# First stage: where each node's edges end, found from sorted targets by rank and compares instead of one-hot counting; last edge pass: eight tiles looked up by matmul instead of six

## The chip, the cores and the metric

One Trainium2 chip (trn2), one core of it. The metric is the device time of one execution in microseconds (us).

## What is computed

A graph has 3125 nodes with 64 features (x), one value a node (node_vec) and 103125 directed edges (src, dst), sorted by dst; every node has a loop edge. Four layers run one after the other, each added to x and normalised:

```python
# layer 0: row, col = src, dst
cdiff = jnp.abs(curvature[row] - curvature[col])[:, None]
msg = x[col] * jax.nn.sigmoid(cdiff * W_curv[:, 0] + b_curv)
mean = segment_sum(msg, row) / jnp.maximum(cnt, 1.0)          # then linear, gelu
# layer 1: mean of edge_attr_64 over src, an MLP on [x, mean, u]
# layer 2, five times
amax, amean = segment_max(x[src], dst), segment_sum(x[src], dst) / jnp.maximum(deg, 1.0)
h = silu(layer_norm(concatenate([amax, amean]) @ wl.T + bl + x @ wr.T, g, b) + h_res)
# layer 3, the last edge pass
msg = jax.nn.relu(x[src] + edge_attr @ W_edge + b_edge)
h = x + segment_sum(msg, dst)                                  # then two linear maps, batch norm
```

## The kernel before

The edges are laid out as 128 partitions of T = 810 edges, in 30 chunks of TC = 27 tiles; a tile is one edge on each partition. Node b * 25 + a is row b of block a: NB = 125 rows, NA = 25 blocks. Each stage is a block in which the engines run their own programs, ordered by semaphores. A stage begins when all engines have ended the one before.

Layer 0 needs x at the target of each edge. As the edges are sorted by target, a node's row is put at the place of its first edge in first_rows, and a scan in the next stage carries it on over the node's other edges.

**The first stage** (tile names prep_) makes what the later ones need. SyncE (SP) loads the inputs, writes 30 pieces of zeros into first_rows in DRAM (one row of 65 numbers for every edge place) and stores xc, that is x with node_vec as a 65th column, as xc_rows. VectorE (DVE) splits src and dst into block and row numbers. The degree of each node is counted: for every chunk VectorE makes two one-hots (L611: 27 x 125, L614: 27 x 25), and 27 matmuls (L668) add up their products in PSUM. A running sum gives the place of each node's first edge, first_row, and its last. GpSimd (POOL) then writes each node's row of xc at first_row in first_rows, by 25 indirect DMAs (L552). Ahead of that it fills five tables with zeros (L543) and gathers head, the row for the first edge of each partition (L547), which waits for all of xc_rows.

**The passes over the edges** of layer 2 (tiles sage_, five times) and layer 3 (tiles last_) fetch h[src] for each chunk in two ways. TC - PICKED tiles are gathered by POOL, one indirect DMA of 128 rows each (L238). The others are looked up on TensorE (PE): for each of 25 blocks VectorE compares the sources with the block's node numbers (make_hots, L260), and matmuls with the three bf16 parts of h pick the rows. The sage pass looks up 10 tiles in the form called lift: the parts are the weights, the compares stream, and two halves of the tiles land on the upper and lower 64 partitions; then VectorE copies the sums (L304, L306) and five transposes (stand, L316) turn them back. The last pass looks up PICKED_LAST = 6 tiles in the form called pick (L271: compares as weights, 192 columns streaming), and VectorE adds up the three parts (L1789). After block MIDDLE = 8, TensorE multiplies the edge attributes with W_edge (L1842 for the looked-up tiles, L1845 for the gathered ones), which needs the message of the chunk before to be out of PSUM:

```python
pe.wait_ge(e_loaded[k], g * 16 + 16)
pe.wait_ge(source_rows.used[1 - k], g + (L * (NCH // 2) + 1 + k))
```

The message (VectorE, L1796) adds gathered rows and edge products; ScalarE (ACT) turns it with a relu into PSUM in two halves, and VectorE scans each half (L1804). VectorE's order in a chunk is written by hand: compares 0 to 4 of the next chunk, the three-part sum, compares 5 to 9, the message, 10 to 13, first scan, 14 to 18, second scan, 19 to 24. The compares lie in a ring of 10.

## Time and profile before

| | |
|---|---|
| time, median of 3 runs | 6714.62 us (6712.58 to 6726.57) |
| the profiled execution | 6723.77 us, its span 6722.0 us |
| TensorE busy | 5639.8 us (84%) |
| VectorE busy | 5393.2 us (80%) |
| GpSimd busy | 4703.3 us (70%) |
| ScalarE busy | 2761.8 us (41%) |
| mean granted TensorE clock | 0.891 of full speed |

The profile is one execution. Its times count from the start of the span. A busy share is an average over stages with different limits, so a stage is read in its own stretch: the first stage ends at 216 us, the last edge pass runs from 5788 to 6604 us. In a row of the timeline, "x27" is the number of instructions merged and the bracket tells the idle time before and what ended it; "PEclk" is the granted clock as a share of 2.4 GHz, so 0.50 is 1.2 GHz.

### The profile page before, as it was taken

The numbers are of one execution on the slowest core, as the hardware profiler recorded it, in microseconds if no ns is written. First come the engines' busy times: TensorE is split into PE (matmuls) and PEld (weight loads), VectorE is DVE, ScalarE is ACT, GpSimd is POOL, SyncE is SP. The second block draws the span as 40 slices with busy tenths as digits, with TensorE's granted clock in tenths as the row PEclk, the third lists the DMA queues.
The fourth block names the chain that finished last, engine by engine and source line by source line (L and its number), as shares of the span: only waits on it lengthen the run. The fifth ranks groups of instructions, "written<-read, shape, count | busy, mean of one in ns | idle before, by whom it ended". The sixth has DMA issues, their size and how long they took to land. (4 is left out here: it accounts for less than half of the span.)

```text
span 6722.0 us, 163921 instructions
## 1 busy us (share of the span) xinstructions
PE 5639.8 (84%) x62976; PEld 4460.8 (66%) x62976; DVE 5393.2 (80%) x10292; ACT 2761.8 (41%) x2184; POOL 4703.3 (70%) x3971
## 2 busy tenths in 40 slices
PE   5488888888389997999889997999889996688985
PEld 5344445454377775777667775777667775688884
DVE  8687878776389996999789996999889996666663
ACT  0233333332145553555545553555545553233331
POOL 4488888888067775777667775777667774477772
PEclk9788888888599997999889997999989997788775
DMA  6465666564323332333323332333323332122221
GB/s 236 89 105 91 105 92 102 93 101 55 76 89 115 123 115 76 115 123 115 111 80 123 115 120 71 120 118 116 117 77 119 114 124 73 40 80 75 77 80 27
DMA packets 402565, 670.85 MB, mean 100 GB/s; under 512 B 205931, under 2 KB 283926, under 8 KB 381381
## 3 DMA queue, kind: packets, MB, share of 16 engines
q0 software_dynamic: 194912, 162.56, 15.6%
q1 hardware_dynamic: 181102, 209.58, 11.9%
q10 hardware_dynamic: 26382, 296.81, 11.0%
q8 instruction: 63, 1.03, 0.1%
q14 instruction: 106, 0.87, 0.0%
HBM read 291.40 MB, written 377.22 MB: 99 GB/s over the span
## 5 line engine op out<-in xcount | busy, mean ns | idle before, releaser
L238 POOL DMA_INDIRECT sage_edges_got<-h_rows,all_index x2550 | 2606.4, 1022 | 1069.3 <-issue 1061.3
L284 PE MATMUL sage_edges_ps_feat<-sage_edges_hots,all_parts 125*64 125x320 bf16 x45000 | 3123.1, 300 | 192.6 <-DVE sage_edges_hots L260 183.7
L284 PEld LDWEIGHTS sage_edges_ps_feat<-sage_edges_hots,all_parts 125*64 125x64 bf16 x45000 | 2569.4, 110 | 728.2 <-DVE sage_edges_hots L260 269.3
L260 DVE TENSOR_SCALAR sage_edges_hots<-all_picked_src,all_node_id 125x1280 bf16<-125x1280 f16 x3750 | 1880.0, 565 | 118.5 <-PE sage_edges_ps_feat L284 58.9
L1139 POOL DMA_INDIRECT table<-scatter_sums,scatter_to_row x600 | 1230.9, 2051 | 247.1 <-issue 124.7
L1067 PE MATMUL scatter_ps_node<-scatter_sum_hots,scatter_row_parts 128*128 128x512 bf16 x3780 | 1019.6, 408 | 169.2 <-DVE scatter_sum_hots L866 169.2
L238 POOL DMA_INDIRECT last_edges_got<-h_rows,all_index x630 | 607.6, 964 | 320.5 <-issue 320.5
L1350 ACT ACTIVATE sage_edges_both<-sage_run_max 128x1728 f32<-128x1728 f32 x150 | 496.9, 3313 | 709.2 <-DVE sage_run_max L1382 709.2
L1067 PEld LDWEIGHTS scatter_ps_node<-scatter_sum_hots,scatter_row_parts 128*128 128x128 bf16 x3780 | 385.0, 104 | 525.9 <-DVE scatter_sum_hots L866 192.0
L1353 ACT ACTIVATE sage_edges_both<-sage_run_sum 128x1728 f32<-128x1728 f32 x150 | 496.3, 3309 | 503.5 <-DVE sage_run_sum L1382 503.5
L1382 DVE TENSOR_TENSOR_SCAN sage_run_sum<-sage_edges_mask_sum,sage_edges_ps_work 128x1792 f32<-128x1792 bf16 x150 | 583.0, 3887 | 5.1
L1382 DVE TENSOR_TENSOR_SCAN sage_run_max<-sage_edges_mask_max,sage_edges_ps_work 128x1792 f32<-128x1792 bf16 x150 | 583.0, 3886 | 5.2
L271 PE MATMUL last_edges_ps_pick<-all_parts,last_edges_hots 125*128 125x192 bf16 x4500 | 447.7, 269 | 71.6 <-DVE last_edges_msg L1789 44.6
L271 PEld LDWEIGHTS last_edges_ps_pick<-all_parts,last_edges_hots 125*128 125x128 bf16 x4500 | 426.7, 108 | 89.4 <-issue 51.0
L818 ACT ACTIVATE scatter_sums<-scatter_ps_mixed 128x129 f32<-128x129 f32 x600 | 167.4, 279 | 626.6 <-PE scatter_ps_mixed L1085 626.6
L260 DVE TENSOR_SCALAR last_edges_hots<-all_picked_src,all_node_id 125x768 bf16<-125x768 f16 x750 | 296.4, 433 | 144.3 <-PE last_edges_ps_pick L271 129.8
L1344 ACT ACTIVATE sage_edges_ps_work<-sage_edges_got 128x1088 f32<-128x1088 f32 x150 | 314.8, 2099 | 151.3 <-DMA sage_edges_got<-h_rows,all_index 151.3
L1085 PEld LDWEIGHTS scatter_ps_mixed<-scatter_rows,scatter_same 128*128 128x128 f32 x1200 | 258.0, 215 | 111.6 <-ACT scatter_sums L818 17.8
L1337 ACT ACTIVATE sage_edges_mask_max<-all_keep_big 128x1792 bf16 (+1 forms) x150 | 254.6, 1698 | 109.2 <-ACT sage_edges_both L1353 109.1
L866 DVE TENSOR_SCALAR scatter_sum_hots<-scatter_col_id,all_src_c 128x3072 bf16<-128x3072 f16 x210 | 224.8, 1070 | 91.4 <-PE scatter_ps_node L1067 84.6
L1085 PE MATMUL scatter_ps_mixed<-scatter_rows,scatter_same 128*128 128x129 f32 x1200 | 255.2, 298 | 0.0
L1339 ACT ACTIVATE sage_edges_mask_sum<-all_keep 128x1792 bf16 (+1 forms) x150 | 252.3, 1682 | 0.0
(347 smaller groups left out, 5028.3 us busy)
## 6 DMA issues: line engine op xcount, KB each, us to landing
scan_rows<-sage_edges_both ACTq DMA_DIRECT2D x150, 1728.0 KB
all_picked_src<-by_tile SPq DMA_DIRECT2D x180, 320.0 KB
sage_edges_got<-h_rows,all_index POOLq DMA_INDIRECT x2550
first_rows<-prep_zero SPq DMA_DIRECT2D x30, 877.5 KB
scatter_filled<-first_rows SPq DMA_DIRECT2D x30, 877.5 KB, 15.6
scatter_rows<-in_edge SPq DMA_DIRECT2D x30, 864.0 KB, 6.2
sum_rows<-last_edges_both ACTq DMA_DIRECT2D x30, 864.0 KB
scatter_tile_hi<-hi_by_tile SPq DMA_DIRECT2D x30, 843.8 KB
```

The source lines that it names most:

```text
L238: pool.indirect_dma_start(got[:, k, i, :], None, rows, bass.IndirectOffsetOnAxis(ap=index[:, k, i:i + 1], axis=0)).then_inc(self.gathered[ ...
L260: nc.vector.tensor_scalar(hots[:, (k * NA + a) % RING, :], tile_src[0:NB, k, PICKED - self.xt:PICKED, :].rearrange("b t e -> b (t e)"), no ...
L271: ins = nc.tensor.matmul(ps_pick[:, k % buffers, j // PAIR, j % PAIR * 3 * D:(j % PAIR + 1) * 3 * D], hots[:, (k * NA + a) % RING, j * P:( ...
L284: return nc.tensor.matmul(ps_feat[side * D:(side + 1) * D, q, 0:SPAN], parts[:, a, s, :], hots[:, (k * NA + a) % RING, at:at + SPAN], star ...
L1067: ins = nc.tensor.matmul(ps_node[:, p, :], row_parts[:, k, i, s, :], sum_hots[:, (k * SUMMED + i) % HOTS, p * 512:(p + 1) * 512], start=Fa ...
L1085: nc.tensor.matmul(ps_mixed[:, j % 2, BESIDE:BESIDE + RW], same[:, k, j, :], rows[:, k, j, :], start=True, stop=True).then_inc(summed, 1)
L1139: pool.indirect_dma_start(tables[at % NT], bass.IndirectOffsetOnAxis(ap=to_row[:, k, i:i + 1], axis=0), sums[:, k, i, :], None, compute_op ...
L1337: nc.scalar.activation(mm3, bc(keep_big[:, bass.ds(i, 1), :], [P, D, W1]), ACT.Copy).then_inc(masks, 1)
L1344: nc.scalar.activation(in3[:, :, 1:1 + source_rows.tp], got[:, k, :, :].rearrange("p t f -> p f t"), ACT.Copy).then_inc(source_rows.used[k ...
L1350: nc.scalar.activation(both[:, :, 0:D].rearrange("p t f -> p f t"), max3[:, :, 1:W1], ACT.Copy).then_inc(rows_ready, 1)
L1353: nc.scalar.activation(both[:, :, D:2 * D].rearrange("p t f -> p f t"), sum3[:, :, 1:W1], ACT.Copy).then_inc(rows_ready, 1)
L1382: v.tensor_tensor_scan(out[:], mask[:], turned, 0.0, keeps, joins).then_inc(scanned, 1)
```

## The change

First stage:
- The one-hots, their matmuls and the running sum go. Instead: for each node, count the partitions whose last target is at or below the node (reached, 25 matmuls of one column). That is the partition in which the node's edges end (near). dst_half, the targets as f16, is written to DRAM as dst_rows, and POOL gathers for each of the 25 blocks the row of 810 targets (near_rows). VectorE counts in each row the targets at or below the node (25 compares with a sum). near * 810 + that count is where the node's edges end; the node before gives the start.
- Two more iotas on POOL, one of 3125 columns; VectorE waits for all six.
- SP's order: dst, x and node_vec first, then src, its turned form, dst_rows, xc_rows, and only then the zeros, the copy of x into h, and by_tile and hi_by_tile.
- POOL's order: near rows, head, then the zeros of the tables, then the placements, which now have 128 rows instead of 125 (the extra ones go to places aside).

Last edge pass:
- PICKED_LAST goes from 6 to 8, so POOL gathers 19 tiles a chunk instead of 21, and compares have 1024 columns instead of 768.
- pick becomes lift_whole, hold_whole, stand_whole: 150 matmuls of 512 columns in one bank on two halves, one copy of 512 columns, four transposes. The edge products of the looked-up tiles are two f32 matmuls of 512 columns instead of six of 64.
- ScalarE's turn is split into gathered and looked-up tiles; the message has its own wait for it.

```diff
-PICKED_LAST = 6
+PICKED_LAST = 8
+SIDE_LAST = PICKED_LAST // 2
...
+    def lift_whole(self, pe, nc, ps_feat, hots, parts, c, k, middle):
+        pe.wait_ge(self.picked, c + 2)
         for a in range(NA):
             pe.wait_ge(self.hot_made, c * NA + (a + 1))
...
+            for s in range(3):
+                for side in range(2):
+                    at = side * SIDE_LAST * P
+                    ins = nc.tensor.matmul(ps_feat[side * D:(side + 1) * D, 0:SIDE_LAST * P], parts[:, a, s, :],
+                                           hots[:, (k * NA + a) % RING, at:at + SIDE_LAST * P],
+                                           start=(a == 0 and s == 0), stop=(a == NA - 1 and s == 2))
             ins.then_inc(self.hot_used, 1)
...
+    def hold_whole(self, dve, nc, ps_feat, feat, c):
+        dve.wait_ge(self.hot_used, c * NA + (NA + RING))
+        nc.vector.tensor_copy(feat[:], ps_feat[:, 0:SIDE_LAST * P]).then_inc(self.picked, 1)
+
+    def stand_whole(self, pe, nc, feat, ps_rows, ident, c):
+        pe.wait_ge(self.picked, c + 3)
+        pe.wait_ge(self.stood_read, c + 1)
+        for j in range(SIDE_LAST):
+            ins = nc.tensor.transpose(ps_rows[:, j * P:(j + 1) * P], feat[:, j * P:(j + 1) * P], ident[:])
+        ins.then_inc(self.stood, 1)
...
+                    sp.wait_ge(asked, REACHED)
+                    sp.dma_start(dst_rows, dst_half[:]).then_inc(dst_put, 16)
+                    sp.wait_ge(xc_ready, 2)
+                    move(sp, nodes(xc_rows[0:N, :]), xc[0:NB, :, :].rearrange("b a d -> b (a d)"), xc_stored)
                     for i in range(30):
                         sp.dma_start(first_flat[:, i * (FZ // 2):(i + 1) * (FZ // 2)],
                                      zero[:, 0:FZ // 2]).then_inc(zeros_stored, 16)
                     sp.dma_start(h_rows[N:N + 1, :], zero[0:1, 0:D]).then_inc(zeros_stored, 16)
                     sp.dma_start(xc_rows[N:N + 1, :], zero[0:1, 0:D + 1]).then_inc(xc_stored, 16)
-                    sp.wait_ge(xc_ready, 2)
-                    move(sp, nodes(xc_rows[0:N, :]), xc[:].rearrange("b a d -> b (a d)"), xc_stored)
+                    move(sp, h[:].rearrange("b a d -> b (a d)"), nodes(t["x"]), x_loaded)
+                    sp.wait_ge(x_loaded, 80)
...
+                    nc.gpsimd.iota(col_node[:], [[1, NA], [NA, NB]], base=0, channel_multiplier=0).then_inc(iota_done, 1)
+                    nc.gpsimd.iota(aside_i[:], [[P, NA]], base=EP, channel_multiplier=1).then_inc(iota_done, 1)
+                    pool.wait_ge(dst_put, 16)
+                    pool.wait_ge(asked, NEAR)
+                    for i, (a0, a1) in enumerate(NEAR_GROUPS):
+                        for a in range(a0, a1):
+                            pool.indirect_dma_start(near_rows[:, a, :], None, dst_rows,
+                                                    bass.IndirectOffsetOnAxis(ap=near[:, a:a + 1], axis=0)
+                                                    ).then_inc(near_got[i], 16)
...
+                    v.tensor_scalar(reached[:], col_node[:], dst_f[:, T - 1:T], None, ALU.is_ge).then_inc(asked, 1)
...
-                    with dve.Fori(0, NCH // 2) as g:
-                        for k in range(2):
-                            dve.wait_ge(hot_used, g * 2 + (k + 1))
-                            v.tensor_tensor(hot_hi[:, k, :, :], bc(count_h[:].unsqueeze(1), [P, TC, NB]),
...
+                    for i, (a0, a1) in enumerate(NEAR_GROUPS):
+                        dve.wait_ge(near_got[i], 16 * (a1 - a0))
+                        for a in range(a0, a1):
+                            ins = v.tensor_scalar(near_rows[0:NB, a, :], near_rows[0:NB, a, :], node_id[:, a:a + 1], 0.0,
+                                                  ALU.is_le, ALU.add, accum_out=upto[:, a:a + 1])
+                    link(ins)
+                    link(v.scalar_tensor_tensor(out=end_f[:], in0=near_f[:], scalar=float(T), in1=upto[:], op0=ALU.mult,
+                                                op1=ALU.add))
...
+                                    for side in range(2):
+                                        at = source_rows.tp + side * SIDE_LAST
+                                        nc.tensor.matmul(ps_feat[side * D:(side + 1) * D, 0:SIDE_LAST * P], w_edge[:],
+                                                         attr[:, k, at:at + SIDE_LAST, :].rearrange("k t e -> k (t e)"),
+                                                         start=False, stop=False)
```

## Rows read from the trace of the kernel before

**Rows 1.** Windows: length, busy us (instructions) per engine, PEclk, DMA share, GB/s.

```profile
60.00:80.00 20.00, 14.58 (x130) 14.17 (x131) 20.00 (x10) 0.00 (x0) 0.00 (x0) 1.00 1.01 411
5710.00:5720.00 10.00, 10.00 (x25) 7.58 (x23) 3.91 (x7) 0.00 (x0) 0.00 (x0) 0.50 0.00 0
5780.00:6600.00 820.00, 714.85 (x6120) 690.88 (x6120) 518.07 (x935) 250.54 (x150) 607.55 (x630) 0.80 0.28 74
```

**Rows 2.** Timeline of the first stage: start, length, engine, line, work.

```profile
0.86 0.23 POOL L535 IOTA prep_grid<- 128x128 int32 x1 [0.40 <-ACTq L498]
1.45 2.89 POOL L540 MEMSET prep_zero<- 128x3354 f32 x1
...
5.43 72.39 SPq L513 DMA_DIRECT2D first_rows<-prep_zero  x30
...
16.86 1.82 DVE L569 COPY prep_xc<-prep_x 125x1600 f32<-125x1600 f32 x1 [11.89 <-DMA all_h<-in_x]
...
103.71 66.22 POOL L547 DMA_INDIRECT prep_head<-xc_rows,prep_ends_i  x1 [96.19 <-DMA xc_rows<-prep_xc]
```

**Rows 3.** Grouped lines, 0 to 500 us: busy us, mean ns, idle before.

```profile
L611 DVE TENSOR_TENSOR prep_hot_hi<-all_count_h,prep_dst_hi 128x3375 bf16<-128x3375 bf16 x30 | 110.2, 3673 | 0.3 <-DVE all_carry_mask L605 0.3
L668 PE MATMUL prep_ps_deg<-prep_hot_lo,prep_hot_hi 128*125 128x25 bf16 x810 | 91.7, 263 | 43.4 <-DVE prep_hot_lo L614 43.4
...
L614 DVE TENSOR_TENSOR prep_hot_lo<-all_count_h,prep_dst_lo 128x675 bf16<-128x675 bf16 x30 | 25.8, 860 | 0.0
```

**Rows 4.** Timeline, first and last placement, the next stage's start.

```profile
175.86 1.24 POOL L552 DMA_INDIRECT first_rows<-prep_xc,prep_first_row  x1 [5.93 <-DVE prep_first_row L633]
...
211.50 1.18 POOL L552 DMA_INDIRECT first_rows<-prep_xc,prep_first_row  x1 [0.30 <-issue]
...
216.35 1.28 ACT L791 ACT_TABLE_LOAD   x1 [216.35 <-PEq L498]
```

**Rows 5.** DMA queues, 4 to 30 us: packets, MB, share of 16 engines.

```profile
q0 software_dynamic: 640, 7.73, 70.9%
q1 hardware_dynamic: 675, 2.20, 29.4%
```

**Rows 6.** Grouped lines in the last pass, 5900 to 6436 us.

```profile
L238 POOL DMA_INDIRECT last_edges_got<-h_rows,all_index x423 | 408.1, 965 | 128.9 <-issue 128.9
...
L260 DVE TENSOR_SCALAR last_edges_hots<-all_picked_src,all_node_id 125x768 bf16<-125x768 f16 x503 | 198.5, 433 | 87.7 <-PE last_edges_ps_pick L271 77.3 <-issue 1.1
...
L1796 DVE TENSOR_TENSOR last_edges_msg<-last_edges_got,last_edges_ps_edge 128x1344 f32<-128x1344 f32 x20 | 31.1, 1554 | 55.5 <-DMA last_edges_got<-h_rows,all_index 55.5
```

**Rows 7.** The gathers' line: ns min/median/max, first and last start.

```profile
L238 POOL DMA_INDIRECT last_edges_got<-h_rows,all_index x630: 940/944/1135, 5787.9 to 6586.2; - x158
```

**Rows 8.** TensorE's timeline in the last pass, two chunks without a wait.

```profile
5821.72 8.48 PE L1845 MATMUL last_edges_ps_edge<-last_edges_w_edge,all_attr 11*128 11x64 f32 x42
5830.13 10.97 PE L271 MATMUL last_edges_ps_pick<-all_parts,last_edges_hots 125*128 125x192 bf16 x96
...
6239.78 4.63 PE L271 MATMUL last_edges_ps_pick<-all_parts,last_edges_hots 125*128 125x192 bf16 x54 [1.54 <-DVE last_edges_msg L1789]
6244.41 1.55 PE L1842 MATMUL last_edges_ps_pick<-last_edges_w_edge,all_attr 11*128 11x64 f32 x12
6245.80 6.12 PE L1845 MATMUL last_edges_ps_edge<-last_edges_w_edge,all_attr 11*128 11x64 f32 x42
6251.85 10.06 PE L271 MATMUL last_edges_ps_pick<-all_parts,last_edges_hots 125*128 125x192 bf16 x96
```

**Rows 9.** Timeline of the sage pass: copy, transposes, lifts.

```profile
2727.61 0.49 DVE L304 COPY sage_edges_feat<-sage_edges_ps_feat 128x320 f32<-128x320 f32 x1
...
2728.16 0.95 PE L316 MATMUL sage_edges_ps_work<-all_ident,sage_edges_feat 128*128 128x128 f32 x5 [0.18 <-DVE sage_edges_feat L304]
...
2729.22 15.68 PE L284 MATMUL sage_edges_ps_feat<-sage_edges_hots,all_parts 125*64 125x320 bf16 x228
```

**Rows 10.** TensorE's timeline, f32 matmuls of 256 columns.

```profile
5700.55 19.84 PE L127 MATMUL mlp_ps_out<-mlp_w_in,mlp_heldA 64*125 64x256 f32 x50 [0.63 <-ACT mlp_heldA L138]
```

More of the change, by code:

```diff
@@ L54 @@
 SPAN = HALVED * P // 2
[L55 to L57 removed]
+PICKED_LAST = 8
+SIDE_LAST = PICKED_LAST // 2
+assert PICKED % 2 == PICKED_LAST % 2 == 0 and SPAN <= 512 and SIDE_LAST * P <= 512
 RING = 10
@@ L402, in program @@
     xc_rows = nc.dram_tensor("xc_rows", [N + 1, D + 1], F32).ap()
-    first_rows = nc.dram_tensor("first_rows", [EP + NB, D + 1], F32).ap()
+    first_rows = nc.dram_tensor("first_rows", [EP + P * NA, D + 1], F32).ap()
+    dst_rows = nc.dram_tensor("dst_rows", [P, T], F16).ap()
     tables = [nc.dram_tensor(f"table{i}", [TROWS, RW], F32).ap() for i in range(NT + 1)]
@@ L413, in program @@
         ident = sb("ident", [P, P])
-        later = sb("later", [P, P])
+        next_one = sb("next_one", [P, P])
         earlier = sb("earlier", [P, P])
@@ L451, in program @@
             dst_f = sb("dst_f", [P, T])
-            dst_hi = sb("dst_hi", [P, T], BF16)
-            dst_lo = sb("dst_lo", [P, T], BF16)
+            dst_half = sb("dst_half", [P, T], F16)
+            col_node = sb("col_node", [P, NA, NB], I32)
+            reached = sb("reached", [P, NA, NB], BF16)
+            one = sb("one", [P, 1], BF16)
+            near = sb("near", [P, NA], I32)
+            aside_i = sb("aside_i", [P, NA], I32)
+            aside = sb("aside", [P, NA])
+            near_f = sb("near_f", [NB, NA])
+            near_rows = sb("near_rows", [P, NA, T], F16)
+            upto = sb("upto", [NB, NA])
             work = sb("work", [P, T])
@@ L565, in _ @@
                     v.tensor_copy(node_id[:], node_i[:])
+                    v.memset(one[:], 1.0)
+                    v.memset(near[:], 0)
+                    v.tensor_copy(aside[:], aside_i[:])
+                    link(v.memset(xc[:], 0.0))
                     link(v.memset(zero_h[:], 0.0))
-                    dve.wait_ge(x_loaded, 80)
-                    v.tensor_copy(xc[:, :, 0:D], x0[:]).then_inc(xc_ready, 1)
-                    v.tensor_copy(xc[:, :, D], curv[:]).then_inc(xc_ready, 1)
+                    dve.wait_ge(loaded, 16)
+                    link(v.tensor_copy(dst_f[:], ends_i[:, 1, :]))
+                    link(v.tensor_scalar(dst_half[:], dst_f[:], float(CENTRE), None, ALU.subtract))
+                    v.tensor_scalar(reached[:], col_node[:], dst_f[:, T - 1:T], None, ALU.is_ge).then_inc(asked, 1)
+                    dve.wait_ge(x_loaded, 48)
+                    v.tensor_copy(xc[0:NB, :, 0:D], x0[:]).then_inc(xc_ready, 1)
+                    v.tensor_copy(xc[0:NB, :, D], curv[:]).then_inc(xc_ready, 1)
+                    dve.wait_ge(answered, BLOCKS)
+                    link(v.tensor_copy(near_f[:], ps_deg[0:NB, 0:NA]))
+                    v.tensor_copy(near[0:NB, :], near_f[:]).then_inc(asked, 1)
                     link(v.tensor_copy(curv_part[:, 0, :], curv[:]))
@@ L657, in _ @@
                     pe.wait_ge(chain, 1)
-                    nc.tensor.matmul(ps_deg[0:NB, 0:NA], zero_h[:, 0:NB], zero_h[:, 0:NA], start=True, stop=False,
-                                     skip_group_check=True)
+                    pe.wait_ge(asked, REACHED)
+                    for a in range(NA):
+                        ins = nc.tensor.matmul(ps_deg[0:NB, a:a + 1], reached[:, a, :], one[:], start=True, stop=True)
+                    ins.then_inc(answered, 1)
                     pe.wait_ge(asked, CONT)
```

138 lines of the change are left out of this document (54 added, 84 removed).

## Prediction

> **What bounds the kernel now.** Two stretches are touched, so two have to be read: the first stage (called prep in the tile names) and the last pass over the edges. The short title of the change names the first alone, but the diff changes both.
>
> I read the prep stage by its timeline. The zero fill of first_rows is issued from 5.43 on, and the fill, the table zeros and the copy to xc_rows keep the DMA engines full until POOL is released at 103.71 [rows 2]. At the same time VectorE makes one-hots: 110 us of the wide kind and 26 us of the narrow kind [rows 3]. POOL's one gather of head, issued at 103.71, takes 66.2 us and ends at 169.9, as that run of two-input compares ends [rows 2]. Only then come the degrees, first_row, and at 175.86 the first of 25 placements into first_rows, 1.48 us apart; the next stage starts at 216.35 [rows 4]. So the end of the stage is set by count, then placement. The zeros are done 72 us before the placement starts, and they are what comes next if the count goes.
>
> The last edge pass I read by its grouped lines and TensorE's timeline. POOL issues a gather every (408.1 + 128.9) / 423 = 1.27 us without a gap, 21 to a chunk: 26.7 us [rows 6]. TensorE is close behind. In a chunk in which it did not wait for the message it needs 1.54 + 4.63 + 1.39 + 6.05 + 10.06 = 23.7 us [rows 8]. The granted clock is 0.80 over the pass [rows 1]: it alternates between 2.4 and 1.2 GHz, and falls in the sparse edge products.
>
> **Prep, part by part.** Removed: the 30 rounds of one-hots and their 810 matmuls [rows 3]. Added ahead of everything: two iotas, for which VectorE now waits. 3125 columns cost between 2.7 us (the memset's 2.89 us for 3354) and 5.6 us (0.23 us per 128 columns) [rows 2]; I take 3.5, so VectorE starts at 8. Its constants, with the zeroing of xc, take some 3 us; dst_f, dst_half and reached are 810, 810 and 3125 elements, at most 1.14 ns each by the copy of 1600 elements in 1.82 us [rows 2], say 3.5 us in all: 14.5. The 25 matmuls of one column (0.11 us each, as 91.7 us for 810 [rows 3]) run beside the two xc copies. The zeros are behind dst_rows and xc_rows on SP's queue, so they start at about 18 instead of 5.4. The inputs have landed by then, since nothing competes.
>
> The fill, by the shapes: the zeros are 27.0 MB, xc_rows 0.8 MB, the 25 gathers of 128 rows of 1620 bytes 5.2 MB, together 32.9 MB, which at 411 GB/s [rows 1] take 80 us: 98. Before, 38.4 MB (zeros 27.0, tables 8.6, inputs 2.9) from 4 on would end at 97.6 by that rate and POOL was released at 103.71, 6 us later. With those 6 us, and 3 for the gathers' small packets, the last write to xc_rows, which is queued behind all zeros, lands at 107 (101 to 116). POOL waits for it, gathers head (1.2 us), issues the five table fills (3 us, from the 0.58 us each that such an issue took) and places from 111.5 on, 64 us sooner than now. The table fills (21 us at 411 GB/s) and the copy to h run under the placements; if POOL could not issue behind the table fills, placing would start at 132.
>
> What the zeros hide: the gathers of near rows. POOL alone needs 25 x 1.27 = 32 us [rows 6]. But the DMA engines share: in the first 26 us POOL's queue put through 640 packets and SP's 675 [rows 5], one for one. So each of the 200 gather packets of an engine waits for one zero packet of 7 KB (0.27 us at 25.7 GB/s) and needs 0.06 itself: 67 us, from 18 to 85. Then twelve compares of 810 elements are left. An upper bound is the narrow one-hot's 0.86 us for 675 elements, so 1.03 and an accumulator read of 0.1; the lower is the f16 compare's 0.43 [rows 3, 6]. That is 5 to 14 us, and the scalar ends 3 more: first_row at 93 to 102, behind 111.5. Without the cover of the zeros this would be on the path. What could hold POOL is VectorE: head took 66 us beside the one-hots [rows 2]. The compares here have one input, and beside such compares in the last pass a gather takes 965 ns, hardly more than the median of 944 [rows 6, 7]; if each of the first 13 held POOL for its 1.1 us, first_row would be at 116 and the gain 5 us less. The Trainium skill, GPSIMD Engine Reference, section Specifications, says that POOL's SBUF interfaces are shared with VectorE's instructions of two SBUF inputs or in a two-port mode, which speaks against the compares too; by it alone the gain would be those 5 us smaller, by the row nothing.
>
> The placements: 25 x 1.48 = 37 us with 125 rows [rows 4], 32 if with 128 rows they go as the gathers [rows 6]. I take 34: 3 saved. Prep: 64 + 3 = 67 us less (range 45 to 78).
>
> **The last pass.** Two gathers fewer make POOL's part 19 x 1.27 = 24.1 us. TensorE's part becomes, per chunk:
> - Hold and stand. VectorE copies 512 columns from PSUM, 0.49 x 512/320 = 0.78 at most, then four transposes, 0.95 x 4/5 = 0.76, with the gaps 1.6 us, for 1.54 now [rows 8, 9].
> - Lifts. 228 matmuls of 320 columns took 15.68 us, 69 ns each, two column halves side by side [rows 9]. At 512 columns that is 0.110, six to a node block 0.66: nine blocks 5.9 us (4.63 now), sixteen 10.5 us (96 x 4.63/54 = 8.2 now).
> - The edge products for the lifted tiles: two matmuls of 512 columns in f32. 256 columns took 19.84/50 = 0.40 us a record at half clock [rows 1, 10], so 512 take about 0.43 at full clock, four records 1.7 us in sequence and 0.85 side by side; I take 1.3, for 1.39 now.
> - The other edge products with the sixteen blocks. In the 11 of 30 chunks without a wait for the message these two pieces sum to 16.2 to 19.5 us, mean 16.9 [rows 8]. Less the 8.2 at full pace, 8.7 are edge products and slow clock. Two tiles fewer are four records, 0.5 us. New: 8.7 - 0.5 + 10.5 = 18.7.
>
> Sum 1.6 + 5.9 + 1.3 + 18.7 = 27.5 us, more than POOL's 24.1 and also than the 26.7 of now. TensorE becomes the bound, and of the 2.6 us a chunk that POOL saves nothing arrives. VectorE covers: five compares (at most 0.58 each, 0.433 x 1024/768) and the message (at most 1.55) [rows 6] end 5.3 us after the copy starts, and TensorE asks for the message after 7.5. ScalarE's split copies lie behind the message, and the second scan is over before block 19 is needed. Cost: 30 x 0.8 = 24 us. Range per chunk: 26.0 (side by side, all chunks as 16.2) to 30.4 (1.7 us, all chunks as 19.5), that is -20 to +110.
>
> **The sum.** The profiled execution took 6723.8 us for its span of 6722.0, 9.2 above the median of 6714.6. 6722.0 - 67 + 24 = 6679.0 of span, 6680.8 of time, and less 9.2 for the median: 6672.
>
> **Rivals.**
> 1. TensorE's clock stays up in the last pass, since it no longer stalls and the wide products keep it busy, or the wide products overlap. Chunks then take 24.1 to 26.0: 20 to 77 us less, in all 6571 to 6628. For it speaks that the lifts of the other pass run at full pace throughout [rows 9]; against it, that the 38 narrow f32 records, in which the clock falls, stay. Chance 0.16.
> 2. Prep gives less: POOL cannot issue behind the table fills, or the near rows come after the zeros. Placing starts up to 21 us later: 6680 to 6695. Chance 0.1.
> 3. Slower than before: the slow clock lasts through the edge products and into the lifts in every chunk. It decides from 28.9 us a chunk on (67/30 = 2.2 above 26.7), and at 30.4 the kernel takes 6714.6 - 67 + 111 = 6759. One chunk without a wait had 19.45 us in these pieces [rows 8]; few had. Chance 0.05.
> 4. The first stage gains nothing: the count was not what it waited for. Then 6739. The waiting of POOL for first_row speaks against it [rows 4]. Chance 0.02.
>
> **The numbers.** The forecast has 0.6; its own range is 6645 to 6705; the remaining 0.07 is loss of both kinds at a smaller size. The range that holds 8 in 10 takes in the near part of rival 1 and all of rival 2: 6615 to 6703. A change below 0.2%, 13 us, can hardly be told from none by a measurement of this kernel; faster by more 0.89, within it 0.05, slower 0.06.
>
> **What will show it.** Placements starting near 111 with POOL released by xc_rows, not by first_row; a near-row gather stretched far past 1 us or landing late; the next stage at 149. In the last pass POOL's gathers in groups with gaps, the message no longer awaited, chunks of 27.5 us, sixteen blocks of lifts in 11 to 13 us and a clock near 0.8. Wrong would be a placement that waits for VectorE, or chunks near 24.

## The result and the profile after

The changed kernel takes 6618.35 us (median of 4 runs, 6607.51 to 6625.88). The kernel before took 6719.66 us beside it (median of 4, 6712.58 to 6726.57). The ratio is 0.9851, 95% interval 0.9838 to 0.9864: 101 us faster. The prediction said 6672 us, 43 below the 6714.62 us that it started from, with a range of 6615 to 6703. The sign and the range hold. The size does not: the gain is more than twice the forecast.

The profiled execution took 6619.77 us for a span of 6618.0, where the one of before had 6722.0. Of the 104.0 us between the spans, the first stage gave 78.2 (the next stage starts at 138.16, it was 216.35) and the last pass 17.4 (from its first lookup on TensorE to the start of the next stage 814.5 us before, 797.1 after). The other 8.4 lie in stages that were not edited. Profiled executions of kernels with the same code there reach the last pass up to 15 us apart (first wide edge product at 5704.76 to 5720.00, two executions of the changed kernel at 5712.41 and 5720.00), so I read nothing into these.

Windows of the changed kernel, columns as in [rows 1]:

```profile
60.00:80.00 20.00, 0.91 (x3) 0.82 (x4) 15.98 (x48) 0.00 (x0) 0.00 (x0) 1.00 1.01 417
5700.00:6500.00 800.00, 758.03 (x5880) 431.38 (x5880) 530.88 (x932) 242.04 (x210) 567.97 (x570) 0.88 0.28 74
```

In the first row the DMA engines are as full as they were [rows 1] with 417 GB/s, but TensorE does next to nothing and POOL nothing: the stretch holds the zero fill, the compares and the few small steps of VectorE from them to first_row. In the second, the granted clock over the last pass is 0.88, it was 0.80, and TensorE is busy 758 of 800 us.

Timeline of the first stage, which answers to [rows 2 and 4]:

```profile
7.26 0.23 DVE L591 TENSOR_SCALAR all_ident<-prep_grid 128x128 f32<-128x128 int32 x1 [7.26 <-POOL prep_aside_i L565]
...
15.81 61.00 SPq L536 DMA_DIRECT2D first_rows<-prep_zero  x30
...
17.43 1.69 POOL L570 DMA_INDIRECT prep_near_rows<-dst_rows,prep_near  x1 [10.20 <-DVE prep_near L613]
...
43.73 1.06 DVE L652 TENSOR_SCALAR_CACHE_REDUCE prep_near_rows<-prep_near_rows,all_node_id 125x810 f16<-125x810 f16 x1 [14.38 <-DMA prep_near_rows<-dst_rows,prep_near]
...
48.64 0.95 POOL L570 DMA_INDIRECT prep_near_rows<-dst_rows,prep_near  x1 [0.30 <-issue]
...
62.22 1.06 DVE L652 TENSOR_SCALAR_CACHE_REDUCE prep_near_rows<-prep_near_rows,all_node_id 125x810 f16<-125x810 f16 x1 [5.70 <-DMA prep_near_rows<-dst_rows,prep_near]
...
76.46 0.18 DVE L667 TENSOR_TENSOR prep_first_row<-prep_nwork,prep_aside 125x25 int32<-125x25 f32 x1
...
97.94 0.94 POOL L574 DMA_INDIRECT prep_head<-xc_rows,prep_ends_i  x1 [48.35 <-DMA xc_rows<-prep_zero]
98.88 2.74 POOL L578 DMA_DIRECT2D table<-prep_zero  x5
101.93 1.02 POOL L583 DMA_INDIRECT first_rows<-prep_xc,prep_first_row  x1 [0.30 <-issue]
...
132.31 0.96 POOL L583 DMA_INDIRECT first_rows<-prep_xc,prep_first_row  x1 [0.30 <-issue]
...
138.16 1.28 ACT L818 ACT_TABLE_LOAD   x1 [138.16 <-PEq L519]
```

The chain can be read off the brackets. VectorE's first_row is ready at 76.6. POOL has been idle for 48.35 us and is released at 97.94 by the last write to xc_rows, which is queued behind all zeros. The placements follow without a wait, one every 1.27 us where it was 1.48. Of what set the stage before (count, then placement) only the placement is left, and the zero fill has taken the place of the count.

TensorE's timeline in the last pass, two chunks, which answers to [rows 8]:

```profile
5999.77 5.09 PE L1880 MATMUL last_edges_ps_edge<-last_edges_w_edge,all_attr 11*128 11x64 f32 x37
6004.79 13.05 PE L275 MATMUL last_edges_ps_feat<-last_edges_hots,all_parts 125*64 125x512 bf16 x96
6018.63 0.66 PE L291 MATMUL last_edges_ps_rows<-all_ident,last_edges_feat 128*128 128x128 f32 x4 [0.79 <-DVE last_edges_feat L284]
6019.22 6.02 PE L275 MATMUL last_edges_ps_feat<-last_edges_hots,all_parts 125*64 125x512 bf16 x54
6025.17 1.07 PE L1876 MATMUL last_edges_ps_feat<-all_attr,last_edges_w_edge 11*64 11x512 f32 x4
6026.17 4.57 PE L1880 MATMUL last_edges_ps_edge<-last_edges_w_edge,all_attr 11*128 11x64 f32 x38
6030.68 12.06 PE L275 MATMUL last_edges_ps_feat<-last_edges_hots,all_parts 125*64 125x512 bf16 x96
```

And the grouped lines of the last pass, 5900 to 6400 us, which answer to [rows 6]:

```profile
L241 POOL DMA_INDIRECT last_edges_got<-h_rows,all_index x370 | 366.5, 990 | 134.1 <-issue 109.1 <-DMA all_picked_src<-by_tile 25.0
L263 DVE TENSOR_SCALAR last_edges_hots<-all_picked_src,all_node_id 125x1024 bf16<-125x1024 f16 x480 | 219.4, 493 | 108.0 <-PE last_edges_ps_feat L275 103.1
L1829 DVE TENSOR_TENSOR last_edges_msg<-last_edges_got,last_edges_ps_edge 128x1216 f32<-128x1216 f32 x19 | 26.8, 1410 | 0.0
```

TensorE has one wait left in a chunk, the 0.8 us for the copy of the feature rows. A chunk, from one wide edge product (L1876) to the next, is 25.96 us (5739.02 to 6465.83 in 28 cycles); before, from L1842 to the next, it was 26.56 (5820.34 to 6564.12). The message now waits for nothing (0.0, it was 55.5 for the gathers), and POOL shows gaps that are not its own issue: TensorE is the bound, as forecast, but at 26.0 and not at 27.5 us.

### The profile page after: what moved, and what is told of

The parts are those of the page before. It is cut to its first block and busy times, and to the rows that moved or that the text cites. A ratio compares the mean times of both kernels' runs of the same rounds, so it can differ in the third digit from the quotient of the medians.

```text
span 6618.0 us, 161892 instructions
## 1 busy us (share of the span) xinstructions
PE 5575.5 (84%) x61949; PEld 4101.6 (62%) x61949; DVE 5301.5 (80%) x10283; ACT 2754.8 (42%) x2244; POOL 4612.0 (70%) x3938
## 5 line engine op out<-in xcount | busy, mean ns | idle before, releaser
L1094 PE MATMUL scatter_ps_node<-scatter_sum_hots,scatter_row_parts 128*128 128x512 bf16 x3780 | 1006.2, 404 | 180.3 <-DVE scatter_sum_hots L893 179.8
L241 POOL DMA_INDIRECT last_edges_got<-h_rows,all_index x570 | 568.0, 996 | 324.5 <-issue 298.2
L275 PE MATMUL last_edges_ps_feat<-last_edges_hots,all_parts 125*64 125x512 bf16 x4500 | 565.2, 416 | 27.2 <-DVE last_edges_hots L263 27.1
L263 DVE TENSOR_SCALAR last_edges_hots<-all_picked_src,all_node_id 125x1024 bf16<-125x1024 f16 x750 | 341.4, 491 | 171.6 <-PE last_edges_ps_feat L275 164.0
L275 PEld LDWEIGHTS last_edges_ps_feat<-last_edges_hots,all_parts 125*64 125x64 bf16 x4500 | 269.2, 120 | 302.7 <-issue 67.2
## 6 DMA issues: line engine op xcount, KB each, us to landing
scatter_filled<-first_rows SPq DMA_DIRECT2D x30, 877.5 KB, 15.8
```

What stands on the lines that cost most here:

```text
L241: pool.indirect_dma_start(got[:, k, i, :], None, rows, bass.IndirectOffsetOnAxis(ap=index[:, k, i:i + 1], axis=0)).then_inc(self.gathered[ ...
L263: nc.vector.tensor_scalar(hots[:, (k * NA + a) % RING, :], tile_src[0:NB, k, PICKED - self.xt:PICKED, :].rearrange("b t e -> b (t e)"), no ...
L275: ins = nc.tensor.matmul(ps_feat[side * D:(side + 1) * D, 0:SIDE_LAST * P], parts[:, a, s, :], hots[:, (k * NA + a) % RING, at:at + SIDE_L ...
L1094: ins = nc.tensor.matmul(ps_node[:, p, :], row_parts[:, k, i, s, :], sum_hots[:, (k * SUMMED + i) % HOTS, p * 512:(p + 1) * 512], start=Fa ...
```

## The experiments

A chunk's length is measured the same way in each: start of the edge products that go into the lifted tiles, from the second chunk to the last, over 28. Each kernel has 4 or more runs, and its ratio is to the runs of before on its own chip (medians 6725.7, 6719.13, 6718.4 and 6721.38 us in the four sets). "Full pace" is the time that the same instructions take at a clock of 2.4 GHz.

**Each part alone.** The first kernel has only the hunks of the first stage, the second only those of the last pass:

```diff
 prep_only
-                    with dve.Fori(0, NCH // 2) as g:      (count by one-hots)
+                    for i, (a0, a1) in enumerate(NEAR_GROUPS):
 last_only
-PICKED_LAST = 6
+PICKED_LAST = 8
-    def pick(...)
+    def lift_whole(...), hold_whole(...), stand_whole(...)
```

> Only the first stage is changed, the last pass is as before. Theory A (the two parts add up; in the trace of after the next stage starts at 138.2 us instead of 216.4): 78 us less than before, ratio about 0.988, next stage at 138, chunks of the last pass 26.8 us with POOL's gathers without a gap. Theory B (the two parts help one another, for example through the addresses of the buffers or the tables' place in the queues): less than 65 or more than 92 us.

> Only the last pass is changed (8 lifted tiles, feature-major). Theory A (the parts add; the pass took 797 us in after where it took 814 before): 15 to 25 us less than before, ratio 0.996 to 0.998, chunks of 26.0 us, TensorE the engine that has no gaps, next stage after the first at 216. Theory B (my forecast of the pass, 27.5 us per chunk, with the first stage's rest somewhere else): 24 us more than before, ratio 1.0036.

Measured: the first stage alone 6636.0 us, ratio 0.9873 (0.9856 to 0.9890), 85 us less by the ratio (90 by the medians), next stage at 137.97. The last pass alone 6711.36 us, ratio 0.9975 (0.9966 to 0.9985), 17 us less by the ratio (14 by the medians), with 25.95 us per chunk and the next stage at 215.93. By the ratios 85 + 17 = 102, and both together gave 0.9851, 100 us. The parts add, and theory A holds for both. My forecast for the pass, 24 us more, is refuted without the first stage having any hand in it.

**The form without the fewer gathers.** 

```diff
-PICKED_LAST = 8
+PICKED_LAST = 6
```

> As after, but the last pass lifts 6 tiles in the new form and gathers 21. Theory A (in the new form TensorE needs far less for 6 tiles, about 22 us per chunk, so POOL's 21 x 1.27 = 26.7 us bounds the chunk as before): chunks of 26.7 us, 17 to 24 us above after, POOL's gathers without a gap. Theory B (the form and not the number of gathers is what made the pass shorter: the wait for the message on TensorE was the cost): chunks of 26.0 us or less, no difference from after within 6 us.

Measured: 6636.24 us, ratio 0.9866 (0.9849 to 0.9882), chunks of 26.65 us. POOL is back at 21 gathers, each 1.27 us after the last and only "issue" between them, and the pass is as long as in the kernel with the first stage alone changed (6636.0 us, chunks of 26.65). So with 21 gathers the new form saves nothing; what helps is that POOL has two gathers fewer. Theory A holds. (What the form is worth where TensorE bounds the pass, the last two runs below show: with six tiles each and no wait for the message, chunks of 23.08 us against 23.89. The old form with eight tiles was not run.) Where TensorE waits for the message again, the clock is lower too (grouped lines, 5900 to 6400 us, of this kernel, and under them the edge products of the changed one):

```profile
L1880 PE MATMUL last_edges_ps_edge<-last_edges_w_edge,all_attr 11*128 11x64 f32 x782 | 149.9, 378 | 0.0
L1876 PE MATMUL last_edges_ps_feat<-all_attr,last_edges_w_edge 11*64 11x384 f32 x72 | 17.9, 579 | 36.3 <-DVE last_edges_msg L1829 36.2
```

```profile
L1880 PE MATMUL last_edges_ps_edge<-last_edges_w_edge,all_attr 11*128 11x64 f32 x731 | 95.4, 290 | 0.0
```

A narrow record takes 378 ns in the mean against 290, and the granted clock is 0.79 (5800 to 6400 us) against 0.89. Whether the waits or the narrower lifts do this, this run can't tell; the last two runs below take the waits away.

**Products spread among the lifts.** After node block 8 and each of the fifteen after it, two or four of the 38 narrow records (one or two tiles), in sixteen groups:

```diff
-                                    for j in range(source_rows.tp):
+                                    n, tp = NA - 1 - MIDDLE, source_rows.tp
+                                    b = a - MIDDLE
+                                    for j in range(-(-b * tp // n), -(-(b + 1) * tp // n) if b < n else tp):
```

> As after, but the 38 narrow f32 edge products of a chunk no longer stand in one block after node block 8: two or three are issued after each of the blocks 8 to 24, between the dense bf16 lifts. Theory A (the slow clock in the pass comes from the one unbroken stretch of sparse f32 products, and its cost of 2.6 us per chunk goes when they are mixed with dense lifts): TensorE needs about 23.4 us at full pace, POOL's 24.1 us becomes the bound, chunks of 24.3 us, 45 to 52 us less than after (6566 to 6575), granted clock of the pass above 0.95. Theory B (the clock depends on the mean activity of the pass, wherever the products stand, or each change between f32 and bf16 products costs a drain of the array of about 0.1 us, 32 per chunk): chunks of 26 us or more, no gain or up to 90 us more than after.

Measured: 6653.17 us, ratio 0.9897 (0.9881 to 0.9914), chunks of 27.16 us: slower than the changed kernel. Both theories were half right. The clock is up through the whole pass:

```profile
5800.00:6400.00 600.00, 581.80 (x4332) 287.38 (x4332) 381.53 (x688) 180.77 (x155) 431.03 (x427) 1.00 0.28 73
```

But each group costs time at both of its ends. TensorE's timeline of this kernel (the ends of matmuls are modelled in the profile, so I count from start to start):

```profile
6015.21 0.84 PE L275 MATMUL last_edges_ps_feat<-last_edges_hots,all_parts 125*64 125x512 bf16 x6
6015.97 0.43 PE L1883 MATMUL last_edges_ps_edge<-last_edges_w_edge,all_attr 11*128 11x64 f32 x2
6016.33 0.84 PE L275 MATMUL last_edges_ps_feat<-last_edges_hots,all_parts 125*64 125x512 bf16 x6
```

A round of six lifts and two records takes 1.12 us (6015.21 to 6016.33). At full pace six lifts are 0.66 (5.95/54 each, from the changed kernel's row) and two records 0.23 (the shortest block of 38 took 4.45 us): 0.23 to 0.24 us are lost per round, and fifteen more rounds than in the changed kernel make 3.6. TensorE's own time at full pace is 1.4 for hold and stand, 5.95 for nine blocks of lifts, 1.0 for the wide products and 15.0 for the rest, together 23.4 us; 23.4 + 3.6 = 27.0, close to the 27.16 that was measured. The Trainium skill, TensorEngine Tiling (Array Packing), section Tiling Modes, says that a change of tiling mode, other than a change of tile, drains the array. The lifts use 64 columns of it and the narrow products all 128, so the rule fits these 0.24 us; no run here separates it from the change of type between bf16 and f32.

**Fewer and longer groups.** Four groups of 8 or 10 records behind blocks 8, 12, 16 and 20, and two of 18 and 20 behind blocks 8 and 16 (a tile is two records; the expectations give the mean, and speak of 17 groups where the spread kernel has sixteen). The changed kernel ran again beside them:

```diff
+                                    b, off = divmod(a - MIDDLE, 4)
+                                    for j in range(b * tp // 4, (b + 1) * tp // 4 if off == 0 and b < 4 else 0):
```

> The changed kernel itself, on the chip and in the hour of the three beside it: about 0.985 of before (101 us less), chunks of the last pass 26.0 us. It is what the three others are set against.

> As after, but the 38 narrow f32 edge products of a chunk go in four groups of 9 or 10 behind node blocks 8, 12, 16 and 20. Theory A (the run with 17 groups showed the clock at 1.00 and 0.24 us for each time the products come between lifts; groups of 10 are short enough to keep the clock up): TensorE needs 23.4 + 3 x 0.24 = 24.1 us, POOL's 24.1 us is as long, chunks of 24.3 to 24.6 us, 40 to 50 us less than after (about 6572 us), granted clock of the pass above 0.95. Theory B (the clock falls with groups this long too): chunks of 26.0 to 26.7 us, 0 to 20 us more than after.

> As four_groups with two groups of 19 behind node blocks 8 and 16. Theory A (a group of 19, 2.2 us at full pace, still keeps the clock up): TensorE 23.6 us, POOL's 24.1 us is the bound, chunks of 24.3 us, 45 to 52 us less than after, clock above 0.95. Theory B (it falls in every group): chunks of 26 us or more with a clock of 0.8 to 0.9, no less than after.

Measured: the changed kernel again 6619.96 us, ratio 0.9843 (0.9827 to 0.9860), chunks of 25.95. Four groups: 6600.93 us, ratio 0.9820 (0.9800 to 0.9839), chunks of 25.45, clock 0.97. Two groups: 6635.15 us, ratio 0.9870 (0.9853 to 0.9886), chunks of 26.53, clock 0.89. Two groups are refuted as a cure: the clock is no higher than in the changed kernel, one round more is paid, and the chunk is 0.6 us longer. Four groups gain 19 us by the medians, but not the 40 to 50 of theory A, though the clock is up: TensorE waits for the message again (15.3 us in 5800 to 6400), for POOL now takes 1.35 us from one gather to the next, where it took 1.29 in the changed kernel and 1.27 before. Its row, and a stretch of this kernel's timeline (VectorE and POOL):

```profile
L241 POOL DMA_INDIRECT last_edges_got<-h_rows,all_index x372 | 388.1, 1043 | 113.4 <-issue 113.4
```

```profile
6014.23 0.94 POOL L241 DMA_INDIRECT last_edges_got<-h_rows,all_index  x1 [0.30 <-issue]
...
6014.87 4.59 DVE L263 TENSOR_SCALAR last_edges_hots<-all_picked_src,all_node_id 125x1024 bf16<-125x1024 f16 x11
6015.48 1.25 POOL L241 DMA_INDIRECT last_edges_got<-h_rows,all_index  x1 [0.30 <-issue]
6017.03 2.07 POOL L241 DMA_INDIRECT last_edges_got<-h_rows,all_index  x1 [0.30 <-issue]
6019.40 0.95 POOL L241 DMA_INDIRECT last_edges_got<-h_rows,all_index  x1 [0.30 <-issue]
```

Beside a train of eleven compares without a pause, two gathers take 1.25 and 2.07 us, but 0.94 as it begins and 0.95 as it ends. The whole stretch says the same: of its 372 gathers (5900 to 6400 us) 162 had no compare beside them, though 72 of these ran beside a scan, the message or a copy, and none took more than 0.95 us; the 210 with a compare beside them took 1.12 in the mean. The prediction had put the cost of compares to POOL at nothing. The compares with a running sum of the first stage do cost nothing: the gathers beside them take 0.94 to 0.95 us (48.64 in the timeline above). The Trainium skill, GPSIMD Engine Reference, section Specifications, says that POOL's SBUF interfaces are shared with VectorE's instructions in a two-port mode or with two SBUF inputs. By this rule compares with one input hold POOL if they run in such a mode; the lengthened gathers fit that for the plain compares, but no run here shows in which mode VectorE works.

**Who bounds the pass.** Two of POOL's 19 gathers left out (their two tiles of edges get zeros for the source rows), once in the changed kernel and once in the one with four groups:

```diff
-                for i in range(self.tp):
+                for i in range(self.sent):          # source_rows.sent = source_rows.tp - 2
...
-                        dve.wait_ge(e_zeroed, 1)
+                        v.memset(got[:, :, source_rows.sent:source_rows.tp, :], 0.0).then_inc(e_zeroed, 1)
+                        dve.wait_ge(e_zeroed, 2)
```

> As after, but POOL leaves out 2 of its 19 gathers in each chunk of the last pass (two tiles of edges get zeros for their source rows, so this part of the computation is left out). Theory A (TensorE bounds the pass, POOL's 24.1 us lies beside its 26.0): POOL's 17 x 1.27 = 21.6 us change nothing, chunks of 26.0 us, within 8 us of after. Theory B (POOL still sets the pace through the message): chunks 2 us shorter, 60 to 75 us less than after.

> As four_groups, but POOL leaves out 2 of its 19 gathers in each chunk of the last pass (two tiles of edges get zeros for their source rows, so this part of the computation is left out). Theory A (with the clock up POOL bounds the pass, where in after it did not): chunks go from 25.4 to TensorE's 24.1 to 24.4 us, 27 to 40 us less than four_groups, and TensorE no longer waits for the message. Theory B (something else holds the chunk at 25.4, such as VectorE's compares or the slow clock): less than 8 us of change.

Measured: in the changed kernel 6620.88 us, ratio 0.9848 (0.9831 to 0.9864), chunks of 26.07: no change against 6619.96, so POOL isn't its bound. With four groups 6562.83 us, ratio 0.9768 (0.9752 to 0.9784), chunks of 24.07: 38 us less than 6600.93, so there POOL is. 24.07 is also TensorE's own sum, 23.4 + 3 x 0.24 = 24.1 us, to within a tenth, and the granted clock is at its upper level throughout, with the order of TensorE's instructions that had 0.97 when it waited for the message:

```profile
5800.00:6400.00 600.00, 579.35 (x4888) 329.38 (x4888) 429.55 (x774) 203.77 (x175) 434.16 (x428) 1.00 0.28 80
```

**Closer groups.** Four groups behind blocks 8, 10, 12 and 14, and three of 12 to 14 records behind 8, 11 and 14:

```diff
-                                    b, off = divmod(a - MIDDLE, 4)
+                                    b, off = divmod(a - MIDDLE, 2)
```

> As four_groups, but the four groups of edge products stand behind node blocks 8, 10, 12 and 14. Theory A (in four_groups the lifts run ahead of VectorE while it scans, VectorE then makes up to 11 compares of 1024 columns without a pause, and a gather of POOL's beside such a train takes 1.2 to 2.5 us instead of 0.94; products that stand closer give VectorE its time back): POOL's gathers mean below 1.00 us instead of 1.04, chunks of 24.4 to 25.0 us instead of 25.4, 10 to 30 us less than four_groups. Theory B (two blocks of lifts between groups are too little dense work, the clock falls as in after): chunks of 26 us, 15 to 25 us more than four_groups.

> As close_groups with three groups of 12 or 13 behind node blocks 8, 11 and 14. Theory A (groups of 13, 1.5 us, still keep the clock up, the trains of compares are shorter than in four_groups): TensorE 23.9 us, chunks of 24.4 to 25.0 us, clock above 0.95. Theory B (the clock falls between groups of 10 and of 19 already here): clock 0.85 to 0.92, chunks of 26.0 us or more.

Measured: close groups 6583.44 us, ratio 0.9799 (0.9783 to 0.9816), chunks of 25.29, clock 0.95, a gather at 1.02 us. Three close ones 6588.91 us, ratio 0.9805 (0.9788 to 0.9821), chunks of 25.06, clock 0.96, a gather at 1.01. Both beat the changed kernel, by 35 and 30 us (medians of 6618.35 and 6619.96; its ratios were 0.9851 and 0.9843, with intervals that begin at 0.9827, above theirs), and are the fastest kernels here whose computation is whole. By the chunks the pass itself gives 20 and 27 of these; the rest the chunks do not show. Between the two, and against four wide groups (0.9800 to 0.9839), the intervals overlap. The reason given for it holds only in part: the gathers' mean fell from 1.04 to 1.02 and not below 1.00, and the chunks of 25.3 us lie outside the 24.4 to 25.0 expected. What sets the chunk here is POOL: it has no wait but its own issue, its gathers follow one another every 1.33 and 1.32 us, and 19 of them make 25.2 and 25.0 us, the chunks to within 0.1. The row of the first (5800 to 6400 us):

```profile
L241 POOL DMA_INDIRECT last_edges_got<-h_rows,all_index x452 | 462.8, 1024 | 137.7 <-issue 137.7
```

**What the first stage hangs on.** POOL's five table fills ahead of the near gathers, where the kernel before had them:

```diff
+                    pool.wait_ge(const_done, 2)
+                    for i in range(NT):
+                        pool.dma_start(tables[i]..., zero[:]).then_inc(table_done[i], 16)
                     pool.wait_ge(dst_put, 16)
                     pool.wait_ge(asked, NEAR)
...                  (and no longer behind the gather of head)
```

> As after, but POOL issues the five table fills (8.6 MB) ahead of the near-row gathers, as the kernel before had them, and no longer behind the gather of head. Theory A (the bytes that go ahead of the last write to xc_rows set when POOL is released): 8.6 MB at 411 GB/s are 21 us, so POOL is released for head at 119 instead of 98 us, less the 2.7 us of issues that are then done: placements from 120 on, next stage at 156, 18 us more than after. Theory B (the placements wait for something else, VectorE's first_row or the queue of POOL): no more than 5 us.

Measured: 6629.58 us, ratio 0.9868 (0.9852 to 0.9885), some 10 us above the changed kernel. Its timeline:

```profile
89.41 0.19 DVE L667 TENSOR_TENSOR prep_first_row<-prep_nwork,prep_aside 125x25 int32<-125x25 f32 x1
...
112.87 0.95 POOL L578 DMA_INDIRECT prep_head<-xc_rows,prep_ends_i  x1 [58.34 <-DMA xc_rows<-prep_zero]
114.31 0.99 POOL L583 DMA_INDIRECT first_rows<-prep_xc,prep_first_row  x1 [0.49 <-issue]
...
150.54 1.28 ACT L818 ACT_TABLE_LOAD   x1 [150.54 <-PEq L519]
```

POOL is released at 112.87, 14.9 us later, and the next stage starts at 150.54, 12.4 later. Theory A is right in kind: bytes ahead of the last write to xc_rows move the stage, and 12.9 us of VectorE's lateness (89.4 for 76.5) does not show. Its size was 21 and 18 us; the fills are issued at 7.2 to 10.1, and from 9 to 18 us they keep DMA engines full that were busy for 0.11 to 0.75 of the time in the changed kernel, so that some 6 us of the 21 cost nothing.

**Waits or form.** The slow clock costs 2.6 us per chunk in the changed kernel, 4.6 in the kernel before and 5.0 in the one with six lifted tiles, where I take as its cost the time of the 42 (38) narrow records and 96 lifts above what they take at full pace. The last two runs leave out five of POOL's 21 gathers, in the old form and in the new one with six lifted tiles, so that TensorE's work is the same and its waits for the message are gone:

```diff
+            source_rows.sent = source_rows.tp - 5
```

> The kernel before, but POOL leaves out 5 of its 21 gathers in each chunk of the last pass (five tiles of edges get zeros for their source rows, so this part of the computation is left out). TensorE then never waits for the gathered rows, and its own time per chunk is left: 20.7 us at full pace and the slow clock. Theory A (the slow clock lasted 4.6 us per chunk, and 3.8 in the chunks without a wait, because of the waits in the pass): it falls to 2.7 us or less, chunks of 23.4 us or less, 90 us or more below before. Theory B (it belongs to the form of the work, lifts of 192 columns beside 42 products, and the waits have no hand in it): 3.8 to 4.6 us stay, chunks of 24.5 to 25.3 us, 35 to 60 us below before.

> As six_lifted (the new form with 6 lifted tiles), but POOL leaves out 5 of its 21 gathers in each chunk of the last pass (five tiles of edges get zeros for their source rows, so this part of the computation is left out). TensorE's own time at full pace is 19.4 us; in six_lifted the slow clock took 5.0 us per chunk. Theory A (the waits for the message make it long): 2.7 us or less are left, chunks of 22.1 us or less, POOL's 16 x 1.27 = 20.3 us beside it. Theory B (the form, with a larger share of sparse products in a chunk than with 8 lifted tiles, makes it long): 4 to 5 us stay, chunks of 23.4 to 24.4 us.

Measured: in the old form 6644.39 us, ratio 0.9890 (0.9874 to 0.9907), chunks of 23.89 us, slow clock 3.2 per chunk, where 4.6 were. In the new form with six tiles 6529.29 us, ratio 0.9712 (0.9696 to 0.9728), chunks of 23.08 us, slow clock 3.6 where 5.0 were. (The second has the new first stage as well, the first has not.) Both theories are half right. The waits took 1.4 us per chunk in either form; the rest stays when they are gone. The changed kernel has less of it, 2.6 for 3.6; its lifts have 512 columns for 384 and its chunk four narrow records fewer, and no run here separates the two. TensorE's timeline of the second:

```profile
6007.93 0.86 PE L1879 MATMUL last_edges_ps_feat<-all_attr,last_edges_w_edge 11*64 11x384 f32 x4
6008.72 5.60 PE L1883 MATMUL last_edges_ps_edge<-last_edges_w_edge,all_attr 11*128 11x64 f32 x42
6014.25 10.58 PE L276 MATMUL last_edges_ps_feat<-last_edges_hots,all_parts 125*64 125x384 bf16 x96
```

No bracket with the message stands in it, and still the 42 records take 5.60 us where 4.9 is full pace, and the 96 lifts 10.58 where it is 8.0.

## Why the prediction missed, step by step

**What bounds the kernel** was read rightly: count, then placement in the first stage, the zeros next; POOL with TensorE close behind in the last pass.

**First stage: 67 forecast, 78.2 measured.** VectorE starts at 7.3 (8 forecast); dst_rows goes at 13.2 and the zeros at 15.8 (18). The start of the placements, 101.93 against 111.5, is the 9.6 us that count. The bytes at 411 GB/s, counted from 18, gave 98, and POOL was released at 97.94. That the two agree is in part luck: the zeros began 2.2 us sooner, so some 2 of the 9 us that I added (6 for the tail seen before, 3 for small packets) were there and 7 were not. The placements go as the gathers with 128 rows, 31.6 us (34 forecast), and some 1 us goes back in the end of the stage. 78.2 is the far end of my range of 45 to 78. Two inner steps missed without weight: the last near gathers landed by 62.2, not 85, since the queues' rows for 18 to 62 us show 1600 gather packets for the 3200 rows, half as many as I had and two rows to each, against 2076 of SP's queue, not one for one; that leaves 100 to an engine, and 100 x 1.3 x 0.27 + 100 x 0.12 is 47 us, not 67, with 0.12 for a packet twice as large; they took 44. And the first near gather took 1.69 us beside VectorE's work, one more 1.32. The 25 compares took 24.6 us, one every 0.98; the twelve that were left took 11.8, inside the 5 to 14. first_row at 76.6 was still 25 us ahead of its user, so that none of this reached the end.

```profile
q1 hardware_dynamic: 2076, 12.83, 72.4%
q0 software_dynamic: 1600, 5.19, 29.2%
```

**Last pass: 24 us more forecast, 17 us less measured. This is the step that failed**, and within it the term "the other edge products with the sixteen blocks", 18.7 us. The four terms of the sum against the trace:
- Hold and stand: 1.6 forecast, 1.4 (0.8 of idle time and 0.6 to the next lift).
- Nine blocks of lifts: 5.9 forecast, 5.95.
- The wide f32 products: 1.3 forecast, 1.00 (6025.17 to 6026.17), four records in little more than the 0.85 of the case "side by side".
- The other edge products with sixteen blocks: 18.7 forecast, 17.6 (25.96 - 1.4 - 5.95 - 1.0).

The last one holds 38 records and 96 lifts, 4.4 + 10.6 = 15.0 us at full pace, and the slow clock on top. Of the 18.7 forecast 3.7 were slow clock, carried over as the mean of those chunks of before that had no wait for the message; it is 2.6. The last two runs bear on this: in the old form, and with no wait for the message in any chunk, it is 3.2, so about 0.5 of my figure went with waits in the neighbouring chunks. The other 0.6, from 3.2 to 2.6, did not come by the new form alone, for with six tiles and no wait that has 3.6; wider lifts or fewer narrow records remain, and which of them it is stays open. That the slow clock is all that separates 26.0 from 23.4 is shown by the two kernels whose clock is at 1.00: with their rounds added, 23.4 comes to 27.0 and 24.1, and 27.16 and 24.07 were measured.

Of the 1.5 us of error per chunk this term is 1.1, the wide products 0.3 and hold and stand 0.2; with a pass of before of 26.56 and not 26.7 us per chunk the cost of 24 comes out at -0.6 x 30 = -18: of the 2.6 us a chunk that POOL saves, 0.6 arrived where I had said that nothing would. 25.96 lies at the near end of my range of 26.0 to 30.4. The balance of the whole miss: 41.4 us here, 11.2 in the first stage, 8.4 in stages not edited, less the 7.8 by which the profiled execution of before was above its median more than that of after (9.2 and 1.4): 53 of 54 us.

**The rivals.** Rival 1, the clock stays up or the wide products overlap, with chunks of 24.1 to 26.0 us and 6571 to 6628 in all, is what came, at its near end and by both of its mechanisms in part (a clock of 0.89 where it was 0.80, and wide products that overlap). It had 0.16. Rival 2 (POOL can't issue behind the fills, near rows late) didn't come. Rival 3 would have needed 28.9 us a chunk where 25.96 came, and rival 4 is refuted by the first stage alone, 85 us less.

**The compares and POOL.** Put at nothing, and in the first stage this was near enough. In the last pass the prediction gave it no price: with 1024 columns instead of 768 a gather took 990 ns, not 965, and in the kernel with four groups, whose compares come in trains, 1043. In the changed kernel TensorE covers it; in those with four or three groups it is the cost that is left.

## What to carry to other kernels

A duration taken from a stretch with a changing clock belongs to the waits and the work around it: when an edit changes those, price the work at full pace first, and put the slow clock on as a term of its own with both ends. Here POOL and TensorE were within 10% of each other, and the next gain lay in the order of TensorE's work (38 sparse products in three or four groups between dense ones, 30 to 35 us) and not in moving more of POOL's work to it; but in such an order VectorE's compares come in longer trains, and these slow POOL down. And a stretch bound by transferred bytes was priced well by bytes and rate: of the 9 us of margin that I put on top, 2 were there.

## What the runs showed of the hardware

- The granted clock of the pass followed the order of the same instructions: 0.89 with 38 sparse f32 records in one block or in two, 0.97 in four of 8 or 10 (1.00 when TensorE no longer waited for the message), 1.00 in sixteen. With TensorE's work unchanged, the waits for the message cost 1.4 us of slow clock per chunk (4.6 to 3.2 and 5.0 to 3.6).
- A group of full-width f32 products between half-width bf16 lifts cost 0.23 to 0.24 us beyond the work of both.
- Two f32 products of 512 columns on two column halves ran side by side: the instruction behind them started 1.00 us after the first of their four records, each 0.61 us long in the profile. In sequence they would take 1.7 us, an estimate from the 0.40 us of a record of 256 columns at half clock [rows 1, 10].
- Trains of one-input f16 compares of VectorE, 1024 columns wide, stretched POOL's gathers from 0.94 to as much as 2.47 us (the longest of 372), and to 3.65 beside the 13 compares at the start of the pass with four groups; with 768 columns the mean stayed at 965 to 968 ns. Beside scans, the message or compares with a running sum a gather kept its 0.94 to 0.95 us.
- An indirect transfer of 128 rows was issued every 1.27 us, one of 125 rows every 1.48 [rows 4].
- A compare with a running sum over 810 f16 elements took 1.05 us and its read of the sum 0.08.
